# A mixture-of-experts slot table: scattered to memory by GpSimd's transfers, or summed on TensorE from one-hot tiles

### Which function is being tuned?

```python
def _L0_ffn_ref(x, router_w, expert_bias, shared_w1, shared_w2, shared_w3, routed_w1, routed_w2, routed_w3):
    # D = 256, H = 1024, RH = 256, E = 16, K = 2
    shared_out = jnp.sum(jax.vmap(lambda w1, w2, w3: _swiglu(x, w1, w2, w3))(shared_w1, shared_w2, shared_w3), axis=0)
    scores = jax.nn.sigmoid(x @ router_w)
    sel_scores = scores + expert_bias
    _, top_idx = jax.lax.top_k(sel_scores, K)
    top_scores = jnp.take_along_axis(scores, top_idx, axis=-1)
    gates = jnp.sum(jax.nn.one_hot(top_idx, E, dtype=scores.dtype) * top_scores[..., None], axis=-2)
    ...
    def body(acc, ws):
        w1, w2, w3, g = ws
        return (acc + _swiglu(xf, w1, w2, w3) * g[:, None], None)
    routed_out, _ = jax.lax.scan(body, jnp.zeros_like(xf), (routed_w1, routed_w2, routed_w3, gf))
    return shared_out + routed_out.reshape(x.shape)
```

### Which lines change?

The table is no longer written to memory. For each group `q` of 128 pairs (one tile of tokens, first or second choice), a pair's place is split into `low` (its row in a block, 0 to 127) and `high` (its block). GpSimd makes two f16 tiles by comparing a row of counters with them: one with a 1 in column `low`, and one with the token number less 2,048 in column `high`. TensorE multiplies them and adds up all 64 groups in one bank, in eight batches of eight between the shared steps 14 to 28; VectorE adds 2,048 behind step 29 and writes `idx`. The tiles lie in a ring of 16 in the buffer `ROWS`, which the row fetches use later.

```diff
@@ -83,6 +83,7 @@
         YS = ROWS[:, 4:8, :]
+        HOT = ROWS[:, :, :].rearrange("p a b -> p (a b)").bitcast(F16).rearrange("p (s n) -> p s n", n=2 * P)
@@ -316,6 +318,9 @@
         POOL_FROM, POOL_TO = 2, J + 1
+        RING, HOTS = 16, 8
+        TABLE_AT = {14 + 2 * g: g for g in range(2 * NT // HOTS)}
+        TABLE_END = max(TABLE_AT) + 1
@@ -359,8 +364,6 @@
-            sp.wait_ge(c_ready, 1)
-            sp.dma_start(slot_token.rearrange("(p b) o -> p (b o)", p=P), zero_idx[:, :]).then_inc(table_zeroed, 16)
@@ -435,8 +438,10 @@
-            pool.memset(zero_idx[:, :], 0)
-            pool.iota(tokid[:, :], pattern=[[P, NT]], base=0, channel_multiplier=1)
+            pool.iota(tokf[:, :], pattern=[[P, NT]], base=-TOK // 2, channel_multiplier=1,
+                      allow_small_or_imprecise_dtypes=True)
+            pool.iota(count_row[:, :], pattern=[[1, P]], base=0, channel_multiplier=0,
+                      allow_small_or_imprecise_dtypes=True).then_inc(iotas, 1)
@@ -501,25 +506,20 @@
             pool.wait_ge(slots_ok, 1)
-            pool.wait_ge(table_zeroed, 16)
-
-            def scatter(t):
-
-                u = t // 4 % 2
-                if t >= 8 and t % 4 == 0:
-                    pool.wait_ge(scat[u], t // 8 * (8 * 16))
-                for k in range(2):
-                    pool.indirect_dma_start(out=slot_token, in_=tokid[:, t:t + 1], in_offset=None,
-                                            out_offset=bass.IndirectOffsetOnAxis(
-                                                ap=sloti[:, k, t:t + 1].bitcast(U32), axis=0))\
-                        .then_inc(scat[u], 16)
-
-            for t in range(NT):
-                scatter(t)
-            for u in range(2):
-                pool.wait_ge(scat[u], NT // 8 * 8 * 16)
-            pool.dma_start(idx[:, :], slot_token.rearrange("(p b) o -> p (b o)", p=P)).then_inc(ld_idx, 16)
-            pool.wait_ge(ld_idx, 16)
+            pool.wait_ge(iotas, 1)
+
+            def one_hots(q):
+
+                t, k = q // 2, q % 2
+                if q >= RING and q % HOTS == 0:
+                    pool.wait_ge(table_mm, q // HOTS - RING // HOTS + 1)
+                pool.tensor_scalar(HOT[:, q % RING, 0:P], count_row[:, :], lowf[:, k, t:t + 1], None, ALU.is_equal)
+                pool.tensor_scalar(HOT[:, q % RING, P:P + NBLK], count_row[:, 0:NBLK], highf[:, k, t:t + 1],
+                                   tokf[:, t:t + 1], ALU.is_equal, ALU.mult).then_inc(one_hot, 1)
+
+            for q in range(2 * NT):
+                one_hots(q)
+            pool.wait_ge(idx_ready, 1)
             pool.wait_ge(st_rows, NC * 16)
@@ -1003,8 +1003,13 @@
                 link(dve.tensor_scalar(highi[:, :, :], posi[:, :, :], 7, None, ALU.arith_shift_right))
-                dve.scalar_tensor_tensor(out=sloti[:, :, :], in0=lowi[:, :, :], scalar=float(NBLK),
-                                         in1=highi[:, :, :], op0=ALU.mult, op1=ALU.add).then_inc(slots_ok, 1)
+                dve.tensor_copy(lowf[:, :, :], lowi[:, :, :])
+                dve.tensor_copy(highf[:, :, :], highi[:, :, :]).then_inc(slots_ok, 1)
+
+            def slot_tokens():
+
+                dve.wait_ge(table_mm, 2 * NT // HOTS)
+                dve.tensor_scalar(idx[:, :], bank[7][:, 0:NBLK], float(TOK // 2), None, ALU.add).then_inc(idx_ready, 1)
@@ -1110,6 +1115,8 @@
                 half += CUTS[n]
+                if n == TABLE_END:
+                    slot_tokens()
@@ -1337,6 +1344,14 @@
+            def table(g):
+
+                pe.wait_ge(one_hot, (g + 1) * HOTS)
+                for q in range(g * HOTS, (g + 1) * HOTS):
+                    last = pe.matmul(bank[7][:, 0:NBLK], HOT[:, q % RING, 0:P], HOT[:, q % RING, P:P + NBLK],
+                                     start=(q == 0), stop=(q == 2 * NT - 1))
+                last.then_inc(table_mm, 1)
+
@@ -1384,6 +1399,8 @@
                         words()
+                    if with_routing and n in TABLE_AT:
+                        table(TABLE_AT[n])
                     shared_rows(n - 1, (n - 1) % J, based(c - 1) if j == 1 and c > 0 else None)
```

More of the change, by code:

```diff
@@ L62, in flamingo_block @@
     xtd = nc.dram_tensor("xtd", (NC * P, 2 * KD * CW), F16, kind="Internal").ap()
-    slot_token = nc.dram_tensor("slot_token", (P * NBLK, 1), I32, kind="Internal").ap()
     yrow = nc.dram_tensor("yrow", (NRUN * P, D), F32, kind="Internal").ap()
@@ L117, in flamingo_block @@
         posi = sb("posi", [P, 2, NT], I32)
-        sloti = sb("sloti", [P, 2, NT], I32)
+        lowf = sb("lowf", [P, 2, NT], F32)
+        highf = sb("highf", [P, 2, NT], F32)
         gate = sb("gate", [P, 2, NT], F32)
-        tokid = sb("tokid", [P, NT], I32)
+        tokf = sb("tokf", [P, NT], F32)
+        count_row = sb("count_row", [P, P], F32)
         blk_word = sb("blk_word", [1, NBLK // 4], I32)
@@ L125, in flamingo_block @@
         idx = sb("idx", [P, NBLK], I32)
-        zero_idx = sb("zero_idx", [P, NBLK], I32)
         arena_at = [0]
@@ L215, in flamingo_block @@
         ld_bias = sem("ld_bias")
-        table_zeroed = sem("table_zeroed")
         pool_apart = sem("pool_apart")
@@ L222, in flamingo_block @@
         c_ready = sem("c_ready")
+        iotas = sem("iotas")
         ws_hi = sem("ws_hi")
@@ L273, in flamingo_block @@
         pad_zero = sem("pad_zero")
-        scat = [sem(f"scat{i}") for i in range(2)]
-        ld_idx = sem("ld_idx")
+        one_hot = sem("one_hot")
+        table_mm = sem("table_mm")
+        idx_ready = sem("idx_ready")
         ld_xtc = [sem(f"ld_xtc{i}") for i in range(2)]
```

### What does the profiler show before the change?

How to read it: one execution, slowest core, us unless ns; L and a number is a source line. 1 busy time by engine, 2 the same in 40 slices (tenths; PEclk the granted TensorE clock), 3 DMA queues, 4 the chain that set the end, 5 groups by cost and what they waited for, 6 DMA issues and landing times.

```text
span 589.7 us, 11185 instructions
## 1 busy us (share of the span) xinstructions
PE 553.5 (94%) x3334; PEld 360.0 (61%) x3334; DVE 386.7 (66%) x878; ACT 251.0 (43%) x546; POOL 277.7 (47%) x269
## 2 busy tenths in 40 slices
PE   4888887998999999999999999999999999999997
PEld 1565665875555666555666666666666655555554
DVE  0647999876787676766656665556665536667765
ACT  2635554667224555555344333344333332323322
POOL 1003554462427787776534443334433035676770
PEclk9988789799999999999999999999999999999999
DMA  8994214224915111001333333333344223374442
GB/s 211 286 372 150 88 72 164 85 107 157 326 36 162 38 54 37 2 15 43 93 114 115 110 110 107 113 115 116 108 108 109 73 61 100 91 237 120 126 147 68
DMA packets 52384, 69.97 MB, mean 119 GB/s; under 512 B 8256, under 2 KB 44416, under 8 KB 52336
## 3 DMA queue, kind: packets, MB, share of 16 engines
q1 hardware_dynamic: 42816, 48.41, 25.4%
q0 software_dynamic: 8944, 18.83, 11.9%
q10 hardware_dynamic: 576, 2.10, 1.1%
HBM read 46.30 MB, written 23.01 MB: 118 GB/s over the span
## 4 chain that ended last, share of the span: by engine, by line
PE 68%; DVE 15%; issue 4%; POOL 3%; ACT 3%; DMA 3%; SPq 3%; DVEq 0%; ACTq 0%; POOLq 0%
PE bank L1351 22%; PE bank L1433 17%; PE bank L1372 12%; PE bank L1453 9%; PE bank L1442 3%; PE bank L1422 3%; DMA X<-in_x 3%; POOL X L476 3%; DVE WR L810 2%; SPq L347 1%; DVE st L838 1%; DVE X L1026 1%; DVE WS L865 1%; DVE G L1048 1%; DVE WR L828 1%
## 5 line engine op out<-in xcount | busy, mean ns | idle before, releaser
L1351 PE MATMUL bank<-XTC,WS 128*128 128x512 f16 x768 | 176.2, 379 | 0.0
L529 POOL DMA_INDIRECT ROWS<-xrow,idx x79 | 76.4, 967 | 106.4 <-PE bank L1422 100.8
L1351 PEld LDWEIGHTS bank<-XTC,WS 128*128 128x128 f16 x768 | 75.1, 98 | 76.9
L1433 PE MATMUL bank<-WR,XTB 128*128 x474 | 115.2, 379 | 0.6 <-issue 0.6
L1372 PE MATMUL bank<-WS,GS 128*128 128x256 f16 x768 | 94.4, 273 | 7.9 <-DVE GS L1054 4.6
L1372 PEld LDWEIGHTS bank<-WS,GS 128*128 128x128 f16 x768 | 73.2, 98 | 34.3 <-DVE GS L1054 12.0
L546 POOL DMA_INDIRECT ROWS<-yrow,posi x64 | 65.5, 1023 | 53.7 <-DMA yrow<-ROWS 23.1
L512 POOL DMA_INDIRECT slot_token<-tokid,sloti x64 | 74.3, 1160 | 23.6 <-issue 19.2
L1124 DVE SCALAR_TENSOR_TENSOR G<-bank,SIL 128x256 f32<-128x256 f32 x79 | 33.6, 425 | 75.3 <-ACT SIL L734 75.2
L734 ACT ACTIVATE SIL<-bank 128x256 f32<-128x256 f32 x79 | 30.3, 383 | 113.8 <-PE bank L1433 113.8
L1048 DVE SCALAR_TENSOR_TENSOR G<-bank,SIL 128x512 f32<-128x512 f32 x63 | 43.5, 691 | 52.4 <-ACT SIL L678 52.0
(11 more groups left out here) (143 smaller groups left out, 692.6 us busy)
## 6 DMA issues: line engine op xcount, KB each, us to landing
yrow<-ROWS SPq DMA_DIRECT2D x79, 128.0 KB, 1.9
WR<-in_routed_w SPq DMA_DIRECT2D x39, 256.0 KB, 5.8
X<-in_x SPq DMA_DIRECT2D x4, 1024.0 KB, 14.2
xrow<-STAGE SPq DMA_DIRECT2D x8, 512.0 KB, 2.9
xtd<-STAGE SPq DMA_DIRECT2D x8, 512.0 KB, 2.6
out<-X SPq DMA_DIRECT2D x7, 512.0 KB, 3.2
WR<-in_ctx_t SPq DMA_DIRECT2D x4, 768.0 KB, 12.6
WR<-in_shared_w SPq DMA_DIRECT2D x3, 1024.0 KB, 15.3
```

The lines of the kernel that those rows point to most:

```text
L529: pool.indirect_dma_start(out=XG[:, u, :], out_offset=None, in_=xrow, in_offset=bass.IndirectOffsetOnAxis(ap=idx[:, b:b + 1].bitcast(U32), ...
L1351: last = pe.matmul(acc[:, :], WS[:, wx, at:at + P], XTC[:, u, xx, k, :], start=(k == 0 and m == 0), stop=(k == KD - 1 and m == 2))
L1433: last = pe.matmul(bank[u][:, :], XTB[:, u, xx, k, :], w, start=(k == 0 and m == 0), stop=(k == KD - 1 and m == 2))
```

### How long did it take before?

| | before |
|---|---|
| median of 3 runs | 588.53 us (586.53 to 588.57) |
| the profiled execution's own time | 591.4 us |
| its span | 589.7 us |
| PE busy in the span | 553.5 us, 94% |
| DVE busy | 386.7 us, 66% |
| ACT busy | 251.0 us, 43% |
| POOL busy | 277.7 us, 47% |
| mean granted TensorE clock | 0.977 of full speed |
| the 64 scattering transfers (L512) | 74.3 us busy on POOL, 1,160 ns each |
| the 79 row fetches (L529) | 76.4 us busy on POOL, 967 ns each |

### What was expected?

TensorE was taken to bound the shared-expert steps; 588.5 + 4.5 (small matmuls) + 0.2 (second conversion) - 0.3 (earlier fetch) = 592.9 us, range 589.5 to 597.0.

### Did it help?

The kernel now needs 4.1% more time.

| | before | after |
|---|---|---|
| median | 589.68 us | 614.17 us |
| ratio, 95% interval | | 1.0406 (1.0362 to 1.0451) |
| span of the profiled execution | 589.7 us | 615.2 us |
| PE busy | 553.5 us | 562.2 us |
| from the shared rows behind step 9 to the first turned routed rows | 99.5 us | 125.9 us |

The kernel became 4.1% slower, 24.5 us, where 592.9 us was forecast. The medians are of ten executions each, and those of one kernel differ mostly ahead of the stage of the change: in the five profiled executions of this document it began between 170.7 and 188.3 us, and what lies behind it took 310.6 to 311.1 us. The last line of the table measures the stage of the change by itself: from the PE row at 179.43 us (after: 178.67 us), where the slots have just been found, to the first transpose of fetched rows at 278.94 us (after: 304.55 us).

What follows compares the result with a forecast made beforehand.

Steps and rivals of the forecast that it cites:

- TensorE bounds this stage, and the table is off its path: Shared-expert steps, 178 to about 279 us: TensorE has no gap; table transfers, their wait and the 0.59 us read cost nothing.
- The one-hots don't hold TensorE up, eight pairs take 4.8 us: GpSimd's one-hot tiles: about 0.6 us for 208 columns in two operations, eight 4.8 us, wanted only every 7.8 us.
- contention as a way to be slower: Shared-expert steps: GpSimd's comparisons might slow VectorE, whose products TensorE needs each step; no size or separate chance given.
- 64 small matmuls cost 3.8 to 7.5 us, most likely 4.5: Added 128x80 matmuls on TensorE, each with a new weight tile: 60 to 117 ns each, 70 ns expected.
- Bringing the fetch forward is worth 0 to 0.5 us: First row fetch at 275.21 us, rows turned at 278.94 us: fetching earlier gains at most 0.5 us.
- A second conversion on VectorE adds some 0.2 us: VectorE, ahead of the product that TensorE waits for: one more conversion costs some 0.2 us.

### Why was the prediction wrong?

The main cause: **GpSimd makes the one-hot tiles too slowly for the places at which TensorE, which works its queue in order, asks for them, most of all because VectorE's operations on two SBUF tiles hold its comparisons up.** A pair of tiles takes GpSimd 1.55 us, a batch of eight 12.4 us, and a batch is asked for every two shared steps, 8.1 us. The last batch runs 22.4 us later than at that distance it would have. Of these, 18.0 us are waits of TensorE before six of the eight batches, 3.4 us are lost in two steps at a lower clock, and some 1 us lies in the modelled ends of matmuls. A third such step behind the last wait adds 1.7 us, and the small matmuls themselves 2.3 us. That is the 26.4 us that the stage grew, from 99.5 to 125.9 us. With 48 of 64 pairs of comparisons left out, and all 64 matmuls kept, the stage took 2.3 us more than in the kernel before; with all of it, 26.4 us more.

- **"TensorE bounds this stage, and the table is off its path": right of the kernel before, and what made the change dear.** No wait of TensorE ended with a scatter: GpSimd's 93 us from the first scatter to the last were hidden. The change gave the same slow engine as much work (98.9 us), and put eight points into TensorE's queue that wait for it, where before there was one at the end. The time of the scatters was indeed worth nothing: without them, and with most comparisons left out, the stage was not shorter but 2.3 us longer, the price of the small matmuls.

- **"The one-hots don't hold TensorE up, eight pairs take 4.8 us": this step failed.** It priced a comparison by the columns of a GpSimd product that took 1.16 us for 512 columns, and got 0.6 us a pair. A comparison of 128 columns took 595 ns when undisturbed (median), one of 80 columns with two operations 633 ns: 1.23 us a pair, 9.8 us a batch, which alone is over the 8.1 us. At the product's rate 128 columns would be 0.29 us, so the time doesn't go by columns at that rate. By itself this error would have cost little: GpSimd began 18.2 us ahead of the first batch, 64 undisturbed pairs take 78.6 us, and the last batch would have run some 4 us late (an estimate from these lengths), not 22.4.

- **The second half of that step: GpSimd beside a busy VectorE.** The mean is 1.55 us a pair, not 1.23; over 64 pairs that is 98.9 against 78.6 us. Of the 20.3 us, 19.3 are in the 36 comparisons that began inside a VectorE operation that reads two SBUF tiles: 11.3 us in the 17 inside the cut of the routed weights, 8.0 us in the 19 inside the operation that makes the low part of the hidden layer. The 20 that began inside VectorE's product with an input in PSUM took at most 0.02 us longer. When the weight cut read a PSUM bank instead of the SBUF tile, the pairs took 1.32 us, the waits fell to 6.9 us, and the stage was 16.4 us shorter. The Trainium skill, page "GPSIMD Engine Reference", section "Key points", says that GpSimd shares its SBUF interfaces with VectorE and contends with VectorE operations that have two SBUF inputs or run in a two-port mode; by that rule, both the cut and the other low-part operation should disturb it and products that read PSUM should not, and this case's traces agree (1.90 us under the cut and 1.00 us under the other in place of 0.63 and 0.60; 0.60 us under the cut from PSUM). The prediction named contention as a way to be slower, but looked for it in VectorE's products; VectorE hardly slowed (its cut 956 to 996 ns), GpSimd did. The kernel before already had it: the scatters' median on GpSimd was 970 ns and their mean 1,160 ns, the 18 scatters that met neither of the two operations took 0.97 us, and the 29 that took over 1.00 us had all met one.

- **"64 small matmuls cost 3.8 to 7.5 us, most likely 4.5": too dear by half.** A batch of eight took 0.28 us, 35 ns a matmul, 2.3 us in all. The lower bound was half of what a 16-column matmul with f32 weights took (120 ns by the group's length, 101 ns from its start to the next one's), the upper one a weight load among the matmuls of 256 columns (117 ns), and both measured something else. From the start of one group to the next, a matmul of 256 columns took 109 ns and one of 80 columns 35 ns, 0.43 and 0.44 ns a column: the pace went by the columns, and the new weights did not show.

- **The clock was not in the sum at all.** After waits of 4.35, 3.49 and 3.31 us, the next two groups of matmuls took 5.58 us in place of 3.90. The granted clock was 0.91 in the three stretches of 20 us that hold them (from 210, 250 and 270 us), which is a part of each at the lower level of 1.2 GHz, and 1.00 in the others from 150 to 350 us. The Trainium skill, page "TensorE: Matmul & The Clock Gate", section "What's actually happening", says that the clock has two levels and falls back to the lower one when TensorE idles; the trace agrees, with 1.68 us lost behind each of the three waits. Waits of 1.24 and 2.31 us were not followed by it, nor was another of 3.31 us. Only the loss behind the last wait made the kernel longer; the other two took the place of waiting for GpSimd, which did not pause.

- **"Bringing the fetch forward is worth 0 to 0.5 us": right.** In the kernel after, the first rows lie ready 20 us before they are turned, and nothing is gained.

- **"A second conversion on VectorE adds some 0.2 us": right in size.** The wait for VectorE at the start of the stage was 0.80 us before and 0.92 to 1.12 us in the four kernels with the change, one execution each.

With the batches three steps apart, which suits GpSimd's rate, the waits at the batches fell to 1.5 us, but the table then came too late for the first rows, 5.0 us, and the kernel took 1.4% more than before. There GpSimd was at the comparisons from 186.3 to 290.0 us, 103.7 us, longer than the whole stage before the change (99.5 us). A placing between the two was not run.

### What carries over to other kernels?

Before work is moved to an idle engine, find the point at which the bounding engine will ask for its result, and divide: time for one batch on the slow engine, beside its neighbours' traffic, against the distance between two askings; then add up the batches to see how late the last one is, since a lead at the start is used up slowly. A long chain on a side engine costs nothing while one wait stands at its end and it is done by then, and costs its whole excess when the bounding engine's queue meets it at every batch. GpSimd's small operations are priced from rows of the same kind and size, with the mean, not the median, where VectorE reads two SBUF tiles beside it.

### What did the runs show of the hardware?

- A GpSimd comparison of 128 columns with a scalar of each partition took 595 ns, and one of 80 columns with a second operation 633 ns, both undisturbed; a product of two tiles of 512 columns took 1.16 us.
- Matmuls of 80 columns with a new f16 weight tile each ran at 35 ns in batches of eight, and those of 256 columns at 109 ns.
- All 17 GpSimd comparisons that began inside VectorE's cut of two SBUF tiles ended after it, one of them after 1.90 us in place of 0.63; the 29 that began inside the same cut with one input in PSUM kept their length.
- Three waits of TensorE of 3.3 to 4.4 us were each followed by 1.68 us lost to the lower clock; another of 3.3 us was not.
